# Loads and bias preparation reordered at the start of a three-layer decoder kernel

**Profiler page.** How to read it: one execution, slowest core, us unless ns; L and a number is a source line. 1 busy time by engine, 2 the same in 40 slices (tenths; PEclk the granted TensorE clock), 3 DMA queues, 4 the chain that set the end, 5 groups by cost and what they waited for, 6 DMA issues and landing times. The chain is left out here.

```text
span 948.0 us, 25350 instructions
## 1 busy us (share of the span) xinstructions
PE 885.1 (93%) x9203; PEld 788.2 (83%) x9203; DVE 632.0 (67%) x1886; ACT 424.2 (45%) x1011; POOL 337.9 (36%) x352
## 2 busy tenths in 40 slices
PE   1678999999989999999999999989999999999994
PEld 1556777777778888888888887889999999999994
DVE  5537878788744777777777665876666566666662
ACT  2354665666433334444443432333333355555552
POOL 4104344433430001000100100067783156666675
PEclk8898999999999999999999999999999999999997
DMA  5389300000120000100010000233432567777654
GB/s 153 89 263 415 160 22 22 22 22 11 34 78 2 25 25 25 37 32 22 22 44 12 14 25 13 89 105 128 144 110 52 121 126 138 130 139 140 98 82 49
DMA packets 77967, 76.87 MB, mean 81 GB/s; under 512 B 20539, under 2 KB 74063, under 8 KB 76623
## 3 DMA queue, kind: packets, MB, share of 16 engines
q1 hardware_dynamic: 62692, 58.14, 20.9%
q0 software_dynamic: 14592, 17.33, 10.1%
q10 hardware_dynamic: 618, 0.54, 0.4%
HBM read 34.94 MB, written 38.93 MB: 78 GB/s over the span
## 5 line engine op out<-in xcount | busy, mean ns | idle before, releaser
L1601 POOL DMA_INDIRECT out<-tok,slot_beside x80 | 125.7, 1571 | 97.3 <-ACT tok L1702 52.8
L1090 PEld LDWEIGHTS bank<-blend_hi,a_part 128*128 128x128 f16 x3072 | 102.2, 96 | 36.9 <-DVE blend_hi L879 28.7
L981 ACT ACTIVATE state<-bank 128x32 f32<-128x32 f32 x256 | 50.5, 197 | 166.4 <-PE bank L1090 164.1
L1090 PE MATMUL bank<-blend_hi,a_part 128*128 128x16 f16 x3072 | 116.3, 170 | 0.5 <-DVE blend_hi L879 0.4
L879 DVE TENSOR_TENSOR blend_hi<-gate,state 128x32 f16<-128x32 f32 x256 | 49.2, 192 | 73.2 <-ACT state L981 71.5
L796 POOL TENSOR_SCALAR ve_in<-mv_in 128x2 f32<-128x2 f32 x16 | 3.5, 217 | 223.3 <-DVE mv_in L838 223.3
L1448 POOL DMA_INDIRECT dispatched<-tok,slot_rank x64 | 66.4, 1038 | 43.1 <-DVE slot_rank L1477 23.9
L1090 PE MATMUL bank<-blend_lo,a_part 128*128 128x16 f16 x1024 | 63.9, 171 | 0.0
L882 DVE TENSOR_TENSOR blend_lo<-blend,blend_hi 128x32 f16<-128x32 f32 x256 | 49.1, 192 | 8.9
L338 POOL TENSOR_TENSOR ctx_sq<-tok 128x512 f32 (+1 forms) x16 | 16.6, 1039 | 104.2 <-DVE sums_all L527 78.9
L603 PE MATMUL bank<-fwd,xn 128*128 128x256 f32 x128 | 33.5, 409 | 21.5 <-DVE xn L456 21.5
(11 more groups left out here) (295 smaller groups left out, 2815.0 us busy)
## 6 DMA issues: line engine op xcount, KB each, us to landing
dispatched<-zeros SPq DMA_DIRECT2D x10, 1088.0 KB, 16.8
tok<-dispatched SPq DMA_DIRECT2D x40, 256.0 KB
resid<-in_x SPq DMA_DIRECT2D x16, 256.0 KB, 2.8
tok<-in_ctx_t SPq DMA_DIRECT2D x2, 2048.0 KB, 11.6
x_after_attention<-resid SPq DMA_DIRECT2D x16, 256.0 KB, 2.1
resid<-x_after_attention SPq DMA_DIRECT2D x16, 256.0 KB, 2.8
tok<-xf SPq DMA_DIRECT2D x16, 256.0 KB, 2.5
out<-resid SPq DMA_DIRECT2D x64, 64.0 KB
```

The costliest lines, as they stand in the source:

```text
L981: nc.scalar.activation(state[q][:, :, t, :], acc[q][:, :, t, :], ACT.Tanh, scale=1.0 / (A_UP * UP)).then_inc(tanh_done, 1)
L1090: last = nc.tensor.matmul(acc[q][:, m, t, :], a_part[i][:, k, m * P:(m + 1) * P], operand[:, k, :], start=False, stop=False, skip_group_ch ...
L1601: nc.gpsimd.indirect_dma_start(out=rows_out, out_offset=bass.IndirectOffsetOnAxis(beside[:, j, k, 1:2].bitcast(U32), 0), in_=yo[j % ECH][: ...
```

**Old kernel.**

| | us |
|---|---|
| median of 3 runs (lowest, highest) | 949.62 (945.22, 949.70) |
| the profiled execution's own time | 949.92 |
| its span in the profile | 948.0 |
| TensorE busy | 885.1 (93% of the span) |
| VectorE busy | 632.0 (67%) |
| ScalarE busy | 424.2 (45%) |
| GpSimd busy | 337.9 (36%) |

**Computes.**

```python
x = x + attn(layernorm(x))            # this layer
x = x + xattn(layernorm(x), ctx, ctx) # a recurrence over the 256 steps
x = x + ffn(layernorm(x))             # 8 experts, top 2, and a shared one

def attn(x):  # ...
    q, k, v = proj(wq, bq), proj(wk, bk), proj(wv, bv)
    # rfft over the tokens of each
    freq_mod = exp(1j * phase_shift) * freq_filter
    attn_fft = abs(q_fft * freq_mod * conj(k_fft * freq_mod))
    attn = softmax(irfft(attn_fft), axis=tokens)
    out = irfft(rfft(attn) * v_fft) @ wo.T + bo
    h = x + out
    return (h - mean(h)) * rsqrt(var(h) + eps) * ln_gamma + ln_beta
```

**Change tried.**

- The query and key weights and the filter get semaphores of their own; VectorE's filter product waits for these alone, and the first iteration's matmuls wait for each part when they use it.
- ScalarE makes the high part of the query and key weights first, then that of the first transform, and then the other high parts; GpSimd starts the first low part once its high part is there.
- VectorE makes the low part of the first transform ahead of the biases, and divides these in three goes: query and key, then value (both early in iteration 0), then the other two (at the end of iteration 0).
- The matmul that adds the query and key biases stands after both halves of the product, in every iteration.
- SyncE loads inputs 1 and 2, then the three columns (bi, bg, decay), then the context, and only then inputs 3 to 15. The context waits for the filtered biases and the low parts, no longer for all bias steps.

```diff
@@ loads (SyncE)
-                sp.dma_start(raw["wqk"][:, :, 0:E], kxm(a["wq_t"])).then_inc(loaded, 16)
-                sp.dma_start(raw["wqk"][:, :, E:2 * E], kxm(a["wk_t"])).then_inc(loaded, 16)
+                sp.dma_start(raw["wqk"][:, :, 0:E], kxm(a["wq_t"])).then_inc(wqk_loaded, 16)
+                sp.dma_start(raw["wqk"][:, :, E:2 * E], kxm(a["wk_t"])).then_inc(wqk_loaded, 16)
...
-                with sp.Fori(1, B) as i:
+                def load_inputs(i):
                     sp.wait_ge(x_loaded, i * 16)
                     sp.dma_start(resid[:, i], a["x"].rearrange("b (k p) e -> p b k e", p=P)[:, i]).then_inc(x_loaded, 16)
 
-                sp.wait_ge(prep, 2 + 8)
+                for i in (1, 2):
+                    load_inputs(i)
+                for name, tile in later_cols.items():
+                    sp.dma_start(tile[:, :], a[name].rearrange("(k p) -> p k", p=P), allow_slow_non_contiguous=True).then_inc(ctx_loaded, 16)
+                sp.wait_ge(prep, 2)
                 sp.wait_ge(w_lo, HALVES)
                 for k in range(KB):
                     sp.dma_start(ctx_all[:, k], a["ctx_t"].rearrange("b p k s -> k p b s")[k]).then_inc(ctx_loaded, 16)
-                for name, tile in later_cols.items():
-                    sp.dma_start(tile[:, :], a[name].rearrange("(k p) -> p k", p=P), allow_slow_non_contiguous=True).then_inc(ctx_loaded, 16)
+                with sp.Fori(3, B) as i:
+                    load_inputs(i)
@@ low parts (GpSimd)
-                pool.wait_ge(w_hi, len(hi) + 1)
                 for name in lo:
+                    pool.wait_ge(w_hi, 1 if name == "wqk" else len(hi) + 1)
@@ high parts (ScalarE)
-                act.wait_ge(loaded, 16 * NLOAD)
-                act.wait_ge(padded, PADDED)
-                for row in (0, LOW_ROW):
...
                 act.wait_ge(scaled, KB)
                 nc.scalar.activation(hi["wqk"][:, :, :], raw["wqk"], ACT.Copy).then_inc(w_hi, 1)
+
+                def other_weights():
+                    act.wait_ge(loaded, 16 * NLOAD)
+                    act.wait_ge(padded, PADDED)
+                    for name in ("wv", "minus0", "evens"):
...
                         nc.scalar.activation(fxt_hi[:, :, :].rearrange("p k f -> p (k f)"), bank[0][:, :], ACT.Copy).then_inc(fx_copied, 1)
+                        if not back:
+                            other_weights()
@@ biases (VectorE)
-                dve.wait_ge(loaded, 16 * NLOAD)
-                dve.wait_ge(rows_loaded, 16 * NROWS)
+                dve.wait_ge(wqk_loaded, 32)
+                dve.wait_ge(filt_loaded, 32)
                 for k in range(KB):
                     nc.vector.tensor_tensor(raw["wqk"][:, k, :], raw["wqk"][:, k, :], filt, ALU.mult).then_inc(scaled, 1)
+                dve.wait_ge(rows_loaded, 16 * NROWS)
...
-                divide_biases(slice(0, NBIAS * E))
+                def first_biases():
+                    nc.vector.tensor_copy(dc3[0:3, :], dc3f[:, :]).then_inc(prep, 1)
+                    dve.wait_ge(prep, steps)
+                    divide_biases(slice(0, 2 * E))
+                    divide_biases(slice(2 * E, 3 * E))
...
                         nc.vector.tensor_tensor(fxt_lo[:, :, :].rearrange("p k f -> p (k f)"), bank[0][:, :], fxt_hi[:, :, :].rearrange("p k f -> p (k f)"), ALU.subtract).then_inc(fx_lo_ready, 1)
+                    if not back:
+                        first_biases()
...
                         nc.vector.tensor_tensor(pn_lo[0:1, :], pn[:, :], pn_hi[0:1, :], ALU.subtract).then_inc(p_lo_ready, 1)
+                    if not back:
+                        divide_biases(slice(3 * E, NBIAS * E))
@@ matmuls (TensorE)
                         if not back:
-                            pe.wait_ge(loaded, 16 * NLOAD)
-                            pe.wait_ge(prep, 2 + 8)
-                            pe.wait_ge(w_lo, HALVES)
+                            pe.wait_ge(w_hi, 1)
...
+                                if f == 0 and n == 1 and not back:
+                                    pe.wait_ge(w_lo, 1)
...
-                            if f == 0:
-                                nc.tensor.matmul(bank[1][:, :], dc3[:, :], bias_parts[:, 0:2 * E], start=False, stop=True)
-                        last.then_inc(qk_done, 1)
+                        if not back:
+                            pe.wait_ge(prep, 2 + 8)
+                        nc.tensor.matmul(bank[1][:, :], dc3[:, :], bias_parts[:, 0:2 * E], start=False, stop=True).then_inc(qk_done, 1)
...
+                        if f == 0 and not back:
+                            pe.wait_ge(w_lo, HALVES)
...
+                            if not back:
+                                pe.wait_ge(prep, 2 + 16)
                             last = nc.tensor.matmul(bank[3][:, 0:E], dc3[:, :], bias_parts[:, 2 * E:3 * E], start=False, stop=True)
...
+                        if isinstance(i, int) and i == 1:
+                            pe.wait_ge(prep, 2 + 24)
```

More of the change, by code:

```diff
@@ L222, in attention @@
         loaded = sem("weights_loaded")
+        wqk_loaded, filt_loaded = sem("wqk_loaded"), sem("filter_loaded")
         rows_loaded = sem("rows_loaded")
@@ L251, in attention @@
         zero_rows = zeros[:, :].rearrange("p (j c) -> p j c", c=ROW)
-        NLOAD = 11
-        NROWS = 2 + NBIAS + 4
+        NLOAD = 9
+        NROWS = NBIAS + 4
         OUTPUT = (6, 0)
@@ L375, in _ @@
                 for h in range(2):
-                    act.dma_start(filt[:, h * E:(h + 1) * E], bcast(a["freq_filter"], P)).then_inc(rows_loaded, 16)
+                    act.dma_start(filt[:, h * E:(h + 1) * E], bcast(a["freq_filter"], P)).then_inc(filt_loaded, 16)
                 for n, v in enumerate(("bq", "bk", "bv", "bo", "bxo")):
@@ L382, in _ @@
                 act.dma_start(beta[:, :], bcast(a["ln_beta"], P)).then_inc(rows_loaded, 16)
-                act.wait_ge(loaded, 16 * NLOAD)
-                act.wait_ge(padded, PADDED)
-                for row in (0, LOW_ROW):
[L386 to L389, removed]
                 act.wait_ge(scaled, KB)
                 nc.scalar.activation(hi["wqk"][:, :, :], raw["wqk"], ACT.Copy).then_inc(w_hi, 1)
+                def other_weights():
+                    act.wait_ge(loaded, 16 * NLOAD)
+                    act.wait_ge(padded, PADDED)
+                    for name in ("wv", "minus0", "evens"):
+                        nc.scalar.activation(hi[name][tuple([slice(None)] * len(shape[name]))], raw[name], ACT.Copy).then_inc(w_hi, 1)
+                    for row in (0, LOW_ROW):
+                        nc.scalar.activation(hi["rows"][row:row + 1, :], raw["rows"][row:row + 1, :], ACT.Copy).then_inc(w_hi, 1)
+                    nc.scalar.activation(hi["cols"][:, :], raw["cols"][:, 0:1].broadcast_to([P, COPIES]), ACT.Copy).then_inc(w_hi, 1)
                 def body(i, front, back, ahead):
@@ L466, in _ @@
                 dve.wait_ge(padded, PADDED)
-                dve.wait_ge(loaded, 16 * NLOAD)
-                dve.wait_ge(rows_loaded, 16 * NROWS)
+                dve.wait_ge(wqk_loaded, 32)
+                dve.wait_ge(filt_loaded, 32)
                 for k in range(KB):
                     nc.vector.tensor_tensor(raw["wqk"][:, k, :], raw["wqk"][:, k, :], filt, ALU.mult).then_inc(scaled, 1)
+                dve.wait_ge(rows_loaded, 16 * NROWS)
                 nc.vector.tensor_tensor(bias3[:, 0:2 * E], bias3[:, 0:2 * E], filt[0:3, :], ALU.mult).then_inc(prep, 1)
-                nc.vector.tensor_copy(dc3[0:3, :], dc3f[:, :]).then_inc(prep, 1)
                 steps = 2
@@ L481, in step @@
                     dve.wait_ge(prep, steps)
-                dve.wait_ge(prep, steps)
                 def divide_biases(cut):
```

**Forecast.** Two waits hold TensorE in the first 75 us of attention, before steady iterations where it is busy throughout. 949.6 - 6.7 (start) - 11.7 (context wait) = about 931 us, range 925 to 938.

**Effect.** The edit saved 1.8% of the run time.

| | before | after |
|---|---|---|
| median, us (lowest, highest) | 947.86 (945.22, 949.70) | 930.57 (928.26, 931.19) |
| ratio, 95% interval | | 0.9819 (0.9802 to 0.9836) |
| span of the profiled execution, us | 948.0 | 929.4 |

What follows compares the result with a forecast made beforehand.

Steps and rivals of the forecast that it cites:

- the wait and the slow transform behind it: Ahead of the fourth transform: TensorE's 10.16 us wait goes and the transform takes 1.89 instead of 3.46 us; net -11.7 us.
- the context land near 35 us: Low parts end about 20.5 us, two transfers of 11.6 us share the queue; GpSimd asks at about 37 us.
- the other side that the prediction named: Context held up, the 10.16 us stay, three goes cost VectorE more than the early start gives: near 953 us; slower 0.02.
- what is saved at the front shifts the end one for one: First 75 us of attention: savings before the steady iterations, where TensorE is busy throughout, move the end equally.
- The early start: Start of attention: filter product at about 9.5 us, first product needs no bias; net -6.7 us.
- the second transform start about 10 us earlier: Transform of the second input: about 10 us earlier, as only 768 of 1280 columns are divided before the second iteration.
- 3.3 us to the third go of the biases: Before the next low part: the other 512 columns cost 5 us, of which 3.3 us come through.
- the two gains: First 75 us of attention: -6.7 us from the start and -11.7 us from the context wait, summed.

**Why the prediction was right in the sum, and where a step was off.**

The forecast was 931 us (925 to 938), a gain of 18.4 us from 949.6 us; the measured time is 930.57 us, 17.3 us less than the 947.86 us of the kernel before. By the trace the gain at the end of attention is 18.46 us.

The main cause is the order of the loads. In the kernel before, the context left only behind the last of the inputs, each of which is issued when the one before has landed: at 53.5 us. It landed at about 68 us (14.1 us after issue, the later of two transfers), and the last column behind it at 69.7 us; GpSimd, which squares the context ahead of its other work, stood for 25.32 us, and TensorE for 10.16 us. With the context and its columns ahead of inputs 3 to 15, and nothing else changed, the kernel took 936.8 us (ratio 0.9881, 0.9858 to 0.9904), and the wait was gone. No run moved the context without its columns; by these landing times the columns made about 2 us of the wait at most. The prediction put this term at 11.7 us: the wait and the slow transform behind it. The first matmuls on the exponentials came 6.55 us earlier in iteration 2 and the products of iteration 3 18.46 us, 11.9 us more. The prediction also had the context land near 35 us, ahead of GpSimd's call at 37 us. It landed by 33.8 us; the call came at 37.98 us, without waiting. So the other side that the prediction named, the context held up behind the second input and the columns, did not come.

That what is saved at the front shifts the end one for one held as well: from iteration 3 to the end of attention the gain stays at 18.46 us.

The early start, in which the first products no longer stand behind all the loads and biases, was put at 6.7 us and gave 6.6 us, but by other terms than those forecast. The prediction had the second transform start about 10 us earlier and then gave back 3.3 us to the third go of the biases. The transform started 8.66 us earlier, at 28.99 us. The third go, the output biases that VectorE divides at the end of iteration 0, takes 4.79 us (29.52 to 34.31 us), as sized, but leaving it out moved the next iteration by only 0.4 us, not by 3.3 us: that is the step that was off. Beside it stood TensorE's clock, which the prediction did not price here: after waits of 4.00, 1.34 and 2.83 us the granted clock was 0.50 (1.2 of 2.4 GHz), and the second transform took 3.78 us instead of 1.99 us. The Trainium skill, "TensorE: Matmul & The Clock Gate", section "HAM oscillation — how this bites in real kernels", tells of waits between groups of matmuls, there for transfers, after which the next group starts at the lower clock; this trace agrees, with 3.78 against 1.99 us.

With that clock TensorE was not ready much before VectorE, so the third go hid behind it. Idle matmuls that kept the clock up brought the transform to 1.99 us, and TensorE then waited 2.23 us for the low part that the third go held up; without the third go as well, the second iteration came 1.6 us earlier. Either of the two alone holds most or all of that 1.6 us back (0.4 us came without the third go, nothing with the clock kept up), so taking one away shows almost nothing. The forecast of 6.7 us met the 6.6 us by luck: a transform put 1.3 us too early, a third go priced at 3.3 us and a clock left out made up for one another.

The prediction added the two gains without saying that one needs the other. With the loads in the old order the early start alone was worth nothing: 948.99 us, ratio 1.0011 (0.9995 to 1.0026). GpSimd's wait grew to 31.33 us and still ended at 69.65 us, because the chain of loads does not wait for the engines: the context left at 53.2 us there, and at 53.5 us in the kernel before. The order of the loads needs no early start; the early start needs the order of the loads.

**What to carry to other kernels.**

When a stall ends at a transfer, ask what starts that transfer: if it is a chain of loads and not an engine, all that is gained ahead of the stall is waited out until the chain is cut. Order loads by when their data is first used, a large one that one engine needs early ahead of small ones that are needed one per iteration. Price the matmuls behind a long wait, or behind several waits in a row, at the lower clock: here the granted clock was 0.50 after the one wait of 16.46 us (28 to 32 us of the kernel before) and after the waits of 4.00, 1.34 and 2.83 us, while one wait of 1.72 us in the kernel before left its transform at 1.99 us. When taking one cause away shows nothing, take away the two together before calling either harmless.

**What the runs showed of the hardware that was not expected.**

- Vector steps took longer beside GpSimd. The same subtraction over 512 columns of the biases took 1.67 us while GpSimd made low parts, and 0.68 us while it was idle; the two rows of after are below. The Trainium skill, "SBUF — State Buffer", section "Who interferes with whom", says that a VectorE instruction with two SBUF inputs contends with a GpSimd instruction that reads SBUF; the trace agrees for this step. Two inputs are not needed for it: with the early start and the old order of loads it was a cast, which has one input, that met a low part, and it took 1.41 us against 0.41 us. In the changed kernel the eight steps over 512 columns took 6.29 us in the first go (14.91 to 21.20 us), with the low parts beside some of them, and 4.79 us in the third, with GpSimd idle.

```profile
16.52 1.67 DVE L496 TENSOR_TENSOR sums_all<-sums_all 3x512 f32<-3x512 f32 x1
...
31.12 0.68 DVE L496 TENSOR_TENSOR sums_all<-sums_all 3x512 f32<-3x512 f32 x1
```

- The three columns are 1 KB each. Issued behind the 4 MB of the context they landed 5.3 to 12.1 us after issue (with the early start and the old order of loads); ahead of it, 2.3 to 2.4 us.
- In the changed kernel the granted clock reads 1.00 from 8 to 15 us, yet the first transform took 3.75 us there (from 9.64 us), as the second did at 0.50 (3.78 us). At the start of this kernel the duration of a known matmul told more than that reading.
